# A graph layer's edge sums and MLP: x transposed and x + b3 in pieces, softplus from PSUM, 1/sqrt on GpSimd, short chunk first

**Trace summary.** The page is one execution under the profiler, slowest core; times in us unless marked ns, Lnnn a source line. Parts: engine busy times, 40 slices in busy tenths (PEclk is TensorE's granted clock), DMA queues, the critical chain, the costliest instruction groups (busy, mean ns, idle before and its releaser), DMA issues.

```text
span 1837.8 us, 63834 instructions
## 1 busy us (share of the span) xinstructions
PE 1755.9 (96%) x15333; PEld 1686.4 (92%) x15333; DVE 1377.6 (75%) x3909; ACT 1104.6 (60%) x3526; POOL 1177.6 (64%) x1477
## 2 busy tenths in 40 slices
PE   7899999999999999999999999999599999999975
PEld 4799989999999999999999999999599999999942
DVE  7877767777777777777777777777478888888846
ACT  1455455455555555555555555555378888888877
POOL 1577777777777777777777777777545554454424
PEclk9899999999999999999999999999799999999998
DMA  6388888877777777777777777777589999999902
GB/s 154 111 266 251 244 238 256 252 236 223 218 225 217 226 212 224 217 222 219 218 221 211 228 212 223 217 224 214 191 282 293 283 286 283 283 283 285 283 22 59
DMA packets 349556, 414.12 MB, mean 225 GB/s; under 512 B 28544, under 2 KB 249776, under 8 KB 347996
## 3 DMA queue, kind: packets, MB, share of 16 engines
q1 hardware_dynamic: 284003, 233.87, 44.9%
q0 software_dynamic: 57840, 176.38, 29.4%
q10 hardware_dynamic: 7689, 3.60, 1.0%
HBM read 233.69 MB, written 180.02 MB: 225 GB/s over the span
## 4 chain that ended last, share of the span: by engine, by line
PE 67%; issue 8%; POOLq 7%; POOL 7%; ACT 3%; DMA 3%; SPq 1%; DVE 0%; ACTq 0%; DVEq 0%
PE ps L1074 58%; POOL sums L519 6%; POOLq L514 5%; PE ps L1148 4%; DMA buckets<-arena,index 2%; PE ps L1041 2%; PE ps L1047 2%; POOL buckets L486 1%; PE ps L1045 1%; ACT arena L939 1%; POOLq L518 1%; ACT arena L942 1%; ACT arena L940 1%; POOLq L519 1%; POOLq L516 1%
## 5 line engine op out<-in xcount | busy, mean ns | idle before, releaser
L1074 PE MATMUL ps<-arena 128*120 (+1 forms) x9672 | 1171.1, 279 | 0.8 <-DVE arena L707 0.3
L1074 PEld LDWEIGHTS ps<-arena 128*120 128x120 f32 x9672 | 1124.0, 184 | 1.4 <-issue 1.1
L486 POOL DMA_INDIRECT buckets<-arena,index x806 | 845.3, 1049 | 272.0 <-issue 226.8
L707 DVE TENSOR_SCALAR arena<-slot_no,slot_f 128x360 f32<-128x360 f16 x1612 | 607.5, 420 | 308.9 <-PE ps L1074 285.7
L888 ACT ACTIVATE arena<-ps 120x387 f32<-120x387 f32 x806 | 397.6, 493 | 564.0 <-PE ps L1074 498.7
L1148 PE MATMUL ps<-mark,members 128*128 128x128 f32 x3648 | 426.6, 279 | 21.2 <-ACT mark L971 21.2
L1148 PEld LDWEIGHTS ps<-mark,members 128*128 128x128 f32 x3648 | 419.7, 194 | 28.1 <-issue 21.4
L756 DVE TENSOR_SCALAR mark<-node_no,members 128x128 f32<-128x128 f16 x1368 | 363.3, 326 | 75.4 <-DMA members<-buckets 38.7
L519 POOL TENSOR_TENSOR sums<-sums,staged 128x128 f32 x456 | 213.8, 469 | 228.4 <-ACT staged L959 210.0
L854 ACT ACTIVATE reach<-block_no,arena 128x120 f16<-128x120 f16 x806 | 310.3, 386 | 0.6 <-PE ps L1084 0.6
L965 ACT ACTIVATE apart<-node_no,members 128x128 f32<-128x128 f16 x456 | 180.3, 395 | 30.7 <-DMA members<-buckets 23.3
(11 more groups left out here) (148 smaller groups left out, 606.4 us busy)
## 6 DMA issues: line engine op xcount, KB each, us to landing
members<-buckets SPq DMA_DIRECT2D x456, 258.0 KB, 3.3
arena<-in_feats SPq DMA_DIRECT2D x201, 512.0 KB
buckets<-arena,index POOLq DMA_INDIRECT x806
arena<-in_xT SPq DMA_DIRECT2D x12, 250.0 KB, 5.6
xn<-in_x ACTq DMA_DIRECT2D x1, 2800.0 KB
out_rows<-xn SPq DMA_DIRECT2D x12, 224.0 KB
arena<-in_src SPq DMA_DIRECT2D x1, 805.5 KB
buckets<-sums,end_now POOLq DMA_INDIRECT x50
```

What stands on the lines that cost most here:

```text
L486: pool.indirect_dma_start(units, bass.IndirectOffsetOnAxis(ap=index[0:SLOTS, s, b:b + 1], axis=0), rows[0:SLOTS, o, :], None).then_inc(sca ...
L707: dve.tensor_scalar(perm[0:TP, b, t, :], slot_no[0:TP, :, :].rearrange("p r b -> p (r b)"), slot_f[0:TP, s % 2, b * TPB + t:b * TPB + t + ...
L1074: mm = pe.matmul(ps[0:SLOTS, MOVED + b, r * ROWF:(r + 1) * ROWF], perm[0:TP, b, t, r * SLOTS:(r + 1) * SLOTS], feat[0:TP, bass.ds(at, 1), ...
```

**Timings so far.**

- median of 3 runs: 1839.99 us
- the profiled execution: 1839.51 us
- its span: 1837.8 us
- TensorE busy: 1755.9 us (96%)
- VectorE busy: 1377.6 us (75%)
- ScalarE busy: 1104.6 us (60%)
- GpSimd busy: 1177.6 us (64%)
- one scatter issue on GpSimd (L486), mean: 1049 ns
- DMA, mean over the span: 225 GB/s

**Task.**

```
# x 6250 x 128; src 206250 node numbers; edge features 206250 x 128; all f32
edge_aggr = zeros(n, 128).at[src].add(edge_features)
combined  = concat([x, edge_aggr, repeat(global_feat)]) @ W_c + b_c
h = softplus(combined @ W1 + b1)
h = softplus(h @ W2 + b2)
y = x + (h @ W3 + b3)
out = (y - mean(y)) / sqrt(var(y) + 1e-5)      # over the 128 features
```

**Patch.** Six things are done:

- The loads of transposed x (`xt`, 13 pieces) no longer go out together behind the first eight member loads, but one after every four turns of eight steps of the summing phase.
- b3 is added tile by tile, one tile in each of 50 turns of VectorE's marking loop, instead of in one instruction ahead of it.
- Softplus uses max(z + c, 0) = max(z, -c) + c. VectorE takes max(z, -c) straight from PSUM and ScalarE no longer writes z + c. The constant c left out of each hidden layer is passed through the next weights: const_2 takes w2 times const_1, and b3all takes w3 times const_2.
- The Newton step moves from VectorE to GpSimd.
- The chunk of two tiles comes first and not last.
- The first matmul of the first chunk waits for the last eviction, no longer for the last addition into `sums`.

```diff
-        chunks = [(c, min(CH, NT - c)) for c in range(0, NT, CH)]
+        FIRST = NT % CH or CH
+        chunks = [(0, FIRST)] + [(c, CH) for c in range(FIRST, NT, CH)]
+        TURN_X = (STEPS // MS - 1) // NCH
@@ SyncE
-            for t0, nt in chunks:
+            for c, (t0, nt) in enumerate(chunks):
+                with sp.Fori(1 + c * TURN_X, 1 + (c + 1) * TURN_X if c < NCH - 1 else STEPS // MS) as i:
+                    for m in range(MS):
+                        sp.wait_ge(summed, i * MS + (m + 1 - MS))
+                        load_members(i * MS + m, m)
                 sp.dma_start(xt[:, t0 * NP_:(t0 + nt) * NP_], xT[:, t0 * NP_:(t0 + nt) * NP_])\
                   .then_inc(xt_loaded, 16)
-            with sp.Fori(1, STEPS // MS) as i:
-                for m in range(MS):
-                    sp.wait_ge(summed, i * MS + (m + 1 - MS))
-                    load_members(i * MS + m, m)
@@ GpSimd
+            def rstd(c):
+                ...
+                pool.wait_ge(guess_ready, c + 1)
+                pool.tensor_tensor(sq, r0, r0, ALU.mult).then_inc(newt_a, 1)
+                pool.wait_ge(newt_a, c + 1)
+                pool.tensor_tensor(br, sq, v, ALU.mult).then_inc(newt_b, 1)
+                pool.wait_ge(newt_b, c + 1)
+                pool.tensor_scalar(sq, br, -0.5, 1.5, ALU.mult, ALU.add).then_inc(newt_c, 1)
+                pool.wait_ge(newt_c, c + 1)
+                pool.tensor_tensor(r, sq, r0, ALU.mult).then_inc(rstd_ready, 1)
+                pool.wait_ge(rstd_ready, c + 1)
+                pool.tensor_tensor(br, mv[0:NP_, s, 0:nt, 0], r, ALU.mult).then_inc(shift_ready, 1)
             for c in range(NCH):
+                rstd(c)
                 normalise(c)
@@ VectorE
-            dve.tensor_tensor(x3, x3, b3all[0:NP_, :].unsqueeze(1).to_broadcast([NP_, NT, D]), ALU.add)\
-               .then_inc(xb_ready, 1)
+            def add_b3(t):
+                part = xn[:, bass.ds(t * D, D)]
+                dve.tensor_tensor(part, part, b3all[0:NP_, :], ALU.add).then_inc(xb_ready, 1)
-            with dve.Fori(1, STEPS // MS) as i:
+            with dve.Fori(1, NT + 1) as i:
                 for m in range(MS):
                     mark_nodes(i * MS + m, m, i)
+                add_b3(i - 1)
+            with dve.Fori(NT + 1, STEPS // MS) as i:
+                for m in range(MS):
+                    mark_nodes(i * MS + m, m, i)
-                dve.scalar_tensor_tensor(act_h[:, layer, c % 2, 0:n], act_z[:, layer, c % 2, 0:n], 0.0,
-                                         act_a[:, layer, c % 2, 0:n], ALU.max, ALU.add).then_inc(hidden[layer], 1)
+                dve.scalar_tensor_tensor(act_h[:, layer, c % 2, 0:n], ps[:, (LIN1, LIN2)[layer] + c % 2, 0:n],
+                                         (less_1, less_2)[layer][:, :], act_a[:, layer, c % 2, 0:n],
+                                         ALU.max, ALU.add).then_inc(hidden[layer], 1)
-            for step in range(NCH + 4):
+            for step in range(NCH + 3):
                 for lag, part in ((3, residual), (1, lambda c: softplus(0, c)), (3, statistics),
-                                  (2, lambda c: softplus(1, c)), (4, rstd)):
+                                  (2, lambda c: softplus(1, c))):
@@ ScalarE
-                act.activation(act_z[:, layer, c % 2, 0:n], z, ACT.Identity, bias=bias[:, :])
@@ TensorE
+            pe.wait_ge(const_1_ready, 1)
+            pe.matmul(ps[:, 6, 2:3], w2[:, :], const_1[:, :], start=True, stop=True).then_inc(const_2_done, 1)
+            pe.wait_ge(const_2_ready, 1)
+            pe.matmul(ps[:, 7, 0:D], const_2[:, :].to_broadcast([P, P]), w3[:, :], start=True, stop=False)
+            pe.matmul(ps[:, 7, 0:D], ones[:, :], b3row[:, :], start=False, stop=True).then_inc(b3_spread, 1)
             def linear1(c):
+                wait(pe, hidden[0], c - 1)
+                pe.wait_ge(xt_loaded, 16 * (c + 1))
+                if c == 0:
+                    pe.wait_ge(evicted, STEPS)
+                pe.matmul(out1, wxa[:, 0, :], xt[:, t0 * NP_:(t0 + nt) * NP_], start=True, stop=False)
                 if c == 0:
                     pe.wait_ge(added, STEPS)
-                wait(pe, abs_done[0], c - 1)
-                pe.wait_ge(xt_loaded, 16 * (c + 1))
-                pe.matmul(out1, wxa[:, 0, :], xt[:, t0 * NP_:(t0 + nt) * NP_], start=True, stop=False)
             def linear2(c):
-                wait(pe, abs_done[1], c - 1)
+                wait(pe, hidden[1], c - 1)
```

More of the change, by code:

```diff
@@ L119, in gnn_bucketed_edge_sum_mlp_layernorm @@
         arena_words = max(2 * TILES + TILES // 2 + XS * CB * TPB * ROWF + 4 * TPB * ROWS * SLOTS + STREAMS * BLK + 5 * JB + STEPS,
-                          N + 3 * 4 * 4 * NP_)
+                          N + 2 * 4 * 4 * NP_)
         arena = sb("arena", [P, arena_words + 64])
@@ L184, in gnn_bucketed_edge_sum_mlp_layernorm @@
         const_1 = sb("const_1", [P, 1])
+        const_2 = sb("const_2", [P, 1])
+        less_1 = sb("less_1", [P, 1])
+        less_2 = sb("less_2", [P, 1])
         b3row = sb("b3row", [1, D])
@@ L189, in gnn_bucketed_edge_sum_mlp_layernorm @@
         CH = 4
-        chunks = [(c, min(CH, NT - c)) for c in range(0, NT, CH)]
+        FIRST = NT % CH or CH
+        chunks = [(0, FIRST)] + [(c, CH) for c in range(FIRST, NT, CH)]
         NCH = len(chunks)
+        TURN_X = (STEPS // MS - 1) // NCH
         late = arena[:, :]
-        assert N + 3 * 4 * CH * NP_ <= arena_words + 64
+        assert N + 2 * 4 * CH * NP_ <= arena_words + 64
         xt = late[:, 0:N]
-        act_a, act_z, act_h = (
+        act_a, act_h = (
             late[:, N + n * 4 * CH * NP_:N + (n + 1) * 4 * CH * NP_].rearrange("p (l s n) -> p l s n", l=2, s=2)
-            for n in range(3))
+            for n in range(2))
         stats = sb("stats", [P, 2, CH, 6])
@@ L298, in gnn_bucketed_edge_sum_mlp_layernorm @@
         const_1_ready = sem("const_1_ready")
+        const_2_done = sem("const_2_done")
+        const_2_ready = sem("const_2_ready")
+        less_ready = sem("less_ready")
         b3_spread = sem("b3_spread")
@@ L525, in _ @@
                     add_sums(i * MS + m, m)
+            def rstd(c):
+                t0, nt = chunks[c]
+                s = c % 2
+                r0, v = guess[0:NP_, s, 0:nt], var[0:NP_, s, 0:nt]
+                sq, br, r = (newt[0:NP_, s, j, 0:nt] for j in range(3))
+                pool.wait_ge(guess_ready, c + 1)
[8 more added lines that the diff above has]
+                pool.tensor_tensor(br, mv[0:NP_, s, 0:nt, 0], r, ALU.mult).then_inc(shift_ready, 1)
             def normalise(c):
@@ L532, in normalise @@
                     pool.tensor_scalar(part, part, newt[0:NP_, c % 2, 2, t:t + 1], newt[0:NP_, c % 2, 1, t:t + 1],
-                                       ALU.mult, ALU.add).then_inc(normed, 1)
+                                       ALU.mult, ALU.subtract).then_inc(normed, 1)
             for c in range(NCH):
+                rstd(c)
                 normalise(c)
@@ L742, in _ @@
                 place(g, g % CB, g // CB, g // CB % XS)
-            dve.wait_ge(x_loaded, 32)
-            dve.wait_ge(b3_ready, 1)
-            x3 = xn[:, :].rearrange("p (t f) -> p t f", f=D)
-            dve.tensor_tensor(x3, x3, b3all[0:NP_, :].unsqueeze(1).to_broadcast([NP_, NT, D]), ALU.add)\
-               .then_inc(xb_ready, 1)
             def mark_nodes(s, m, turn):
@@ L758, in mark_nodes @@
                 last.then_inc(marked, 1)
+            def add_b3(t):
+                part = xn[:, bass.ds(t * D, D)]
+                dve.tensor_tensor(part, part, b3all[0:NP_, :], ALU.add).then_inc(xb_ready, 1)
             for m in range(MS):
                 mark_nodes(m, m, 0)
-            with dve.Fori(1, STEPS // MS) as i:
+            dve.wait_ge(x_loaded, 32)
+            dve.wait_ge(b3_ready, 1)
+            with dve.Fori(1, NT + 1) as i:
[3 more added lines that the diff above has]
+            with dve.Fori(NT + 1, STEPS // MS) as i:
                 for m in range(MS):
@@ L768, in softplus @@
                 n = chunks[c][1] * NP_
+                if c == 0:
+                    dve.wait_ge(less_ready, 2)
                 dve.wait_ge(log_done[layer], c + 1)
-                dve.scalar_tensor_tensor(act_h[:, layer, c % 2, 0:n], act_z[:, layer, c % 2, 0:n], 0.0,
-                                         act_a[:, layer, c % 2, 0:n], ALU.max, ALU.add).then_inc(hidden[layer], 1)
+                dve.scalar_tensor_tensor(act_h[:, layer, c % 2, 0:n], ps[:, (LIN1, LIN2)[layer] + c % 2, 0:n],
+                                         (less_1, less_2)[layer][:, :], act_a[:, layer, c % 2, 0:n],
+                                         ALU.max, ALU.add).then_inc(hidden[layer], 1)
             def residual(c):
@@ L777, in residual @@
                 if c == 0:
-                    dve.wait_ge(xb_ready, 1)
+                    dve.wait_ge(xb_ready, NT)
```

(17 more changed lines are left out.)

**Effect.** Faster: a run takes 1.1% less time than it did.

The changed kernel takes 1819.97 us (median of 4 runs, 1819.51 to 1821.66) against 1839.93 us before (4 runs): 19.96 us less, a ratio of 0.9893 with a 95% interval of 0.9876 to 0.991. The profiled execution has a span of 1819.8 us, before it was 1837.8 us. The profiled execution of the changed kernel was its longest (1821.66 us), so the two spans lie 18.0 us apart and not 20.0 us.

What follows compares the result with a forecast made beforehand. It took the summing phase as bound by busy DMA engines and TensorE, the closing stage by ScalarE, then VectorE's loop. 1840.0 - 6.5 (handover) - 5 (loads) + 3 (summing phase) - 7.7 (closing stage) = 1823.8 us; range 1817 to 1831 us.

Steps and rivals of the forecast that it cites:

- The long addition held GpSimd off: Handover: the 6.83 us VectorE addition of b3 delays GpSimd's scatter, on the path; the change gives back 6.5 us.
- The loads of transposed x starved TensorE: Handover: thirteen loads ahead of the ninth member load leave TensorE idle 5.21 us; spreading them gives back about 5 us.
- The cost of 3 us in the summing phase: Summing phase: 2.7% more traffic mostly fits, fifty small VectorE adds take up to 10 us; 3 us put down for both.
- VectorE's loop of softplus, third matmul, residual and statistics: Closing stage: without two ScalarE activations this loop sets the pace, 4.57 us per chunk instead of 5.21 us.
- the gain of 7.7 us: Closing stage: twelve chunks at 0.64 us less each.
- that balance: Closing stage: short first chunk and early matmul shorten filling about 3 us; longer last chunk and GpSimd square root lengthen emptying likewise.
- ScalarE's need of about 4.1 us per chunk: Closing stage: ScalarE's time per chunk once two 0.66 us activations are gone, below VectorE's 4.57 us.
- The way to a slower kernel: Whole kernel: transfers cost 11 us, adds 10 us, closing stage keeps its pace; about 1849 us; slower by over 0.2%: chance 0.02.

**Why the prediction was right, and where its terms were off.**

The forecast was 1824 us with a range of 1817 to 1831 us; measured were 1819.97 us. It was a sum of three gains and one cost, and the cost and two of the gains were mis-sized, in directions that partly cancel. That the number came as near as 4 us owes something to luck.

**The main cause of the measured outcome** is the handover from the edge phase to the summing phase, with the first steps after it. VectorE's long addition of b3 no longer holds up GpSimd's last scatters, and the loads of transposed x no longer stand ahead of the member loads that TensorE waits for. In numbers: 6.55 of the 18.0 us between the two spans lie ahead of the first member load, and 6.12 us in the summing phase. The closing stage gave 3.92 us; 1.70 us are scatter of the unchanged edge phase.

**The long addition held GpSimd off: right, in cause and size.** It was read from a 7.51 us scatter record beside a 6.83 us VectorE instruction, and put at 6.5 us. With b3 added in pieces and nothing else changed, the way from the first matmul of the weight folding to the first member load fell from 14.17 to 7.65 us, and the kernel took 1832.53 us against 1840.12 us. With the long addition kept but starting 0.12 us after the last scatter had started, that way was 7.86 us. So the order did the harm, a scatter that starts beside a running long addition, and not the addition itself. This is in line with the Trainium skill (SBUF — State Buffer, sections Who interferes with whom and Summary: rules for kernel authors): a VectorE instruction with two SBUF inputs contends with a GpSimd instruction that reads SBUF, and whichever is second waits until the first has finished. The other order shows no wait here: the addition that started second took its usual 6.83 us. The first of these sections infers that such an addition would leave the writing of DMA descriptors alone; here the scatter took 7.51 us beside it and 0.99 us clear of it, and the measurement decides.

What the prediction did not see is that the change secures this gain twice. The new constants lengthen the folding: b3all is written 4.33 us after the first folding matmul (1304.91 - 1300.58), where it was 1.18 us, and a delay of this kind alone takes the addition out of the scatters' way. Hence b3 in pieces alone gave 7.6 us, the loads spread alone 8.2 us and the closing stage's change alone 12.6 us, 28.4 us in sum, where all together gave 20.0 us. Of the 8.4 us too many, 6.3 us are this gain counted twice (14.17 - 7.86).

**The loads of transposed x starved TensorE: right in cause, too small in size.** The thirteen loads stood ahead of the ninth member load. The prediction took the 5.21 us for which TensorE stood idle, and rounded to 5 us. Spread alone, the loads gave 8.2 us, and the summing phase fell from 433.1 to 424.3 us. The missing part is the clock: after the stall the granted clock was 0.60 of full speed for 6.4 us, between the levels of 1.2 and 2.4 GHz, where it was 1.00 with the loads spread (35 matmuls recorded against 59, some 2.6 us by estimate). The first 17 additions into `sums` took 24.7 us before and 16.5 us with the loads spread; the other 439 took about 408 us in both. In the changed kernel these first 17 took 18.3 us, with one more short wait for member loads, which is why it shows 6.12 us there and not 8.8 us. The same loads and additions in the kernel with GpSimd's scaling changed gave 16.9 us, so this wait comes and goes with the run.

**The cost of 3 us in the summing phase: wrong, it was nil.** The 3.2 MB of transposed x, now loaded during the summing phase, and the 50 additions of b3 were thought to take something. After the first 17 additions the phase took 408.4 us before, 408.7 us after, 407.8 us with the loads alone and 408.0 us with b3 alone. The DMA engines went from 0.91 to 0.93 busy and TensorE's matmuls in 100 us from 862 to 861.

**The closing stage: the pace was right, the end was not.** VectorE's loop of softplus, third matmul, residual and statistics was to set the pace at 4.57 us per chunk; it is 4.47 us. But the gain of 7.7 us was to follow from it, with a shorter filling and a longer emptying in balance at about 3 us each, and it was 3.92 us. The step that failed is that balance: the emptying, from the last residual addition to the end, grew by 4.8 us (8.6 to 13.4 us). The prediction priced the move of the square root to GpSimd and overlooked that the scaling changed with it from mult and add to mult and subtract, because GpSimd now computes the shift without its minus sign. One scaling of 125x128 takes 792 ns in that form against 448 ns. GpSimd's chunk of 4.51 us is then longer than VectorE's 4.47 us; when the guesses near the end come 3.46 and 3.10 us apart it cannot follow, and it takes up the last chunk 2.69 us after that is ready. With the second operation turned back into an addition, and nothing else changed (the shift is then added with the wrong sign), the way from the stage's first residual addition to the end fell from 68.3 to 64.1 us: the subtraction cost 4.2 us.

That kernel took 1814.61 us, 5.4 us less, and its whole stretch from the last addition into `sums` to the end was 6.4 us shorter (71.6 against 78.0 us). The other 2.2 us lie ahead of the first residual addition, where no scaling has run yet: there the granted clock was 0.50 for 6 us in the changed kernel and 1.00 in the other. Why the clock fell in one execution and not in the other stays open; TensorE had stood idle for about as long in both.

Without the subtraction the closing stage would have gained about 3.9 + 4.2 = 8.1 us, an estimate, near the 7.7 us of the forecast. That is in part luck too. With the addition, the time from the first to the last residual addition fell by 5.5 us (60.0 to 54.5 us) and not by 7.7 us: before, only eight of its twelve spacings took 5.21 us, three took 4.86 to 4.88 us and the short last chunk 3.71 us. The emptying grew by 1.0 us and not by 3 us. ScalarE's need of about 4.1 us per chunk does not follow from 5.21 - 2 * 0.66 = 3.89 us, but it was busy 4.03 us of a chunk's 4.47 us, so VectorE's loop stayed the longer.

**Moving the Newton step to GpSimd was not what sped the stage up.** Put back on VectorE, with the shift's minus sign and so with mult and add, its five operations fit into the time in which VectorE waits for the third matmul: the pace stayed at 4.47 us with 0.37 us of waiting left. The kernel took 1816.53 us, less than the changed kernel's 1819.97 us. From the first residual addition to the end it took 64.1 us, the same as with the step on GpSimd and the addition.

**The way to a slower kernel** that the prediction named needed a summing phase without room for the added loads and a closing stage at its old pace. Neither was there.

**What to carry to other kernels.**

When a short instruction of one engine has a record many times its usual length, look at what another engine started just before it. Moving either in time is enough, and an unrelated change can do that by accident, so parts tested alone need not add up. A stall of TensorE between two dense stretches can cost its own length and time at a lower clock after it; price both. When two runs are compared over a stretch that starts with such a stall, look at the granted clock there first: here it made 2.2 us between instructions that were the same. When a step moves to another engine, compare every operation that its consumers now use, their kind as well as their count.

**What the runs showed of the hardware that was not expected.**

- GpSimd's tensor_scalar on 125x128 f32, with two per-partition scalars from SBUF, took a median of 448 ns with mult and add, and 792 ns with mult and subtract. The timeline agrees: four in a row take 1.73 or 1.74 us in the one form and 3.12 us in the other, a spacing of (1.74 - 0.45) / 3 = 0.43 us and (3.12 - 0.79) / 3 = 0.78 us. The Trainium skill (Perfetto Trace Analysis, section GPSIMD Engine Instruction) advises to time GpSimd by the spacing of starts, not by reported durations; here both say the same within 5%. The form with an addition also gave 448 ns in the kernel with the Newton step on VectorE, which computes the reference in full. Other pairs of operations were not tried.
- The 50 additions of b3, with two SBUF inputs of 125x128 and a median of 280 ns each, ran during GpSimd's additions into `sums` at no visible cost in time (408.0 us against 408.4 us for the last 439 steps), where one such addition of 6.83 us cost 6.5 us. GpSimd's additions beside them were held, up to 0.79 us where 0.46 us is the median, but GpSimd had idle time there.
- The same hold stands in the closing stage before the change. Eight of GpSimd's 50 scalings took 862 to 865 ns, and each of them began 0.16 to 0.18 us after VectorE's softplus instruction with two SBUF inputs, which lasts 0.70 to 0.72 us. In the run with the addition, where that instruction takes one input from PSUM, 11 of the 50 scalings began beside it and took 447 to 449 ns.
- One GpSimd operation on 125x4 starts 0.28 us after the one whose result it takes, and one on VectorE 0.20 us after.
